# A pipelined transformer layer on one core: another order of work on the DMA queue, on TensorE, ScalarE and VectorE

**Trace summary.** How to read it: one execution, slowest core, us unless ns; L and a number is a source line. 1 busy time by engine, 2 the same in 40 slices (tenths; PEclk the granted TensorE clock), 3 DMA queues, 4 the chain that set the end, 5 groups by cost and what they waited for, 6 DMA issues and landing times.

```text
span 1456.7 us, 39837 instructions
## 1 busy us (share of the span) xinstructions
PE 1278.0 (88%) x15492; PEld 857.0 (59%) x15492; DVE 1026.5 (70%) x1740; ACT 718.3 (49%) x2795; POOL 213.6 (15%) x436
## 2 busy tenths in 40 slices
PE   2587428899999999999999999999999999999975
PEld 2465426666666666666666666666666666666632
DVE  7898576676767777777777777777777777777642
ACT  3353365553545555555555555555555555555510
POOL 1687100111111111111111111001111000111000
PEclk9999769999999999999999999999999999999987
DMA  5389441454555555555655555555555455565431
GB/s 200 89 217 264 124 130 31 93 105 81 110 110 109 111 109 111 109 110 109 110 110 110 104 105 109 103 97 104 107 107 104 101 99 107 110 110 95 81 80 51
DMA packets 339131, 161.25 MB, mean 111 GB/s; under 512 B 303504, under 2 KB 322064, under 8 KB 338976
## 3 DMA queue, kind: packets, MB, share of 16 engines
q1 hardware_dynamic: 338976, 158.84, 52.5%
HBM read 49.75 MB, written 33.55 MB: 57 GB/s over the span
## 4 chain that ended last, share of the span: by engine, by line
PE 32%; DVE 22%; SPq 12%; DMA 12%; ACT 12%; issue 8%; POOL 1%; DVEq 0%; ACTq 0%; POOLq 0%
PE ps L537 17%; PE ps L524 13%; DMA arena<-arena 11%; ACT arena L783 8%; DVE arena L1136 5%; SPq L416 4%; SPq L393 3%; SPq L346 2%; DVE arena L1048 2%; DVE arena L1170 2%; SPq L367 2%; DVE arena L1145 1%; PE ps L472 1%; DVE arena L1164 1%; DVE stage L1188 1%
## 5 line engine op out<-in xcount | busy, mean ns | idle before, releaser
L783 ACT ACTIVATE arena<-arena 128x64 f32<-128x64 f32 x1024 | 339.8, 333 | 37.6 <-DVE arena L1145 37.6
L537 PE MATMUL ps<-arena,wqkv_s 128*128 128x128 f16 x6144 | 357.3, 220 | 0.1
L537 PEld LDWEIGHTS ps<-arena,wqkv_s 128*128 128x128 f16 x6144 | 351.3, 99 | 0.9 <-issue 0.3
L524 PE MATMUL ps<-wo_s,arena 128*128 128x512 f16 x1536 | 336.7, 379 | 1.8 <-DVE arena L1048 1.8
L524 PEld LDWEIGHTS ps<-wo_s,arena 128*128 128x128 f16 x1536 | 150.2, 98 | 183.1 <-issue 2.1
L524 PE MATMUL ps<-wb_s,arena 128*128 128x512 f16 x768 | 176.6, 388 | 32.0 <-DMA arena<-arena 32.0
L854 POOL TENSOR_SCALAR arena<-arena 128x1 f32<-128x1 f32 x64 | 37.3, 583 | 1109.5 <-DVE arena L1222 899.5
L783 ACT ACTIVATION_READ_ACCUMULATOR arena<-arena 128x1 f32 x1024 | 191.4, 187 | 0.0
L717 ACT ACTIVATE arena<-ps 128x512 f16<-128x512 f32 x128 | 76.4, 597 | 212.9 <-PE ps L537 187.7
L524 PE MATMUL ps<-wa_s,arena 128*128 128x512 f16 x768 | 179.8, 385 | 0.0
L1048 DVE TENSOR_TENSOR arena<-ps,arena 128x512 f16<-128x512 f32 x128 | 85.2, 686 | 116.3 <-ACT arena L717 116.3
(11 more groups left out here) (152 smaller groups left out, 1385.0 us busy)
## 6 DMA issues: line engine op xcount, KB each, us to landing
arena<-h_rows SPq DMA_DIRECT2D x64, 512.0 KB, 4.4
h_rows<-arena SPq DMA_DIRECT2D x64, 256.0 KB, 4.3
out_rows<-arena SPq DMA_DIRECT2D x32, 512.0 KB, 3.5
stage<-in_L_attn_Wqkv SPq DMA_DIRECT2D x1, 4352.0 KB, 13.8
stage<-in_L_attn_Wo SPq DMA_DIRECT2D x8, 512.0 KB, 5.7
arena<-in_x SPq DMA_DIRECT2D x16, 128.0 KB, 4.5
wb_s<-in_L_ffn_A_w SPq DMA_DIRECT2D x1, 2048.0 KB, 19.3
stage<-in_L_ffn_B_w SPq DMA_DIRECT2D x1, 2048.0 KB, 8.5
```

The source lines that it names most:

```text
L524: mm = pe.matmul(dst, xt[:, s, k, :], w[:, ws, k, cols], start=(k == 0 and n == 0), stop=(k == ktiles - 1 and n == 2))
L537: mm = pe.matmul(bank[BANK_OF[user]][:, (m % 4) * P:(m % 4 + 1) * P], wqkv_s[:, ws, k, m * P:(m + 1) * P], x1T[:, s, k, :], start=(k == 0 ...
L783: ins = act.activation(v, v, ACT.Exp, bias=nmax[:, h:h + 1], accum_out=ssum[:, h:h + 1])
```

**Starting point.**

| | before |
|---|---|
| median of 3 runs | 1455.93 us (1452.51 to 1461.55) |
| profiled execution, its own time | 1458.52 us |
| its span | 1456.7 us |
| granted TensorE clock, mean | 0.971 |
| TensorE (PE) busy | 1278.0 us, 88% |
| VectorE (DVE) busy | 1026.5 us, 70% |
| ScalarE (ACT) busy | 718.3 us, 49% |
| GpSimd (POOL) busy | 213.6 us, 15% |
| 16 DMA engines, queue of SyncE | 52.5% |

**Reference program.**

```python
# x is C: (64 images, 64, 64, 2); h comes out as 64 images x 64 rows x 1024
def tok(A_abslog, A_phase, C, L):           # H = N = 64, L = 1024
    A = exp(A_abslog + 1j * A_phase)
    dtA = log(A)
    Cc = (C[..., 0] + 1j * C[..., 1]) * (A - 1) / dtA
    K = exp(dtA[:, :, None] * arange(L))
    return 2 * einsum('chn,hnl->chl', Cc, K).real

def attn(x, Wqkv, Wo):                      # 32 heads of 32, one k and one v for all
    qkv = x @ Wqkv                          # 1024 -> 1024 + 32 + 32
    scores = einsum('bqhd,bkd->bhqk', q, k) * 32 ** -0.5
    scores = where(causal, scores + alibi, -1e30)
    probs = softmax(scores)
    return einsum('bhqk,bkd->bqhd', probs, v).reshape(B, S, H) @ Wo

def ffn(x, A_w, B_w, Wq_w, keys):           # 64 experts of rank 8, top 16
    s = (x @ Wq_w.T) @ keys.T               # 64 scores a row
    gate = softmax over the 16 largest of s, 0 elsewhere
    z = (x @ A_w.T).reshape(..., 64, 8) * gate[..., None]
    return z.reshape(..., 512) @ B_w.T * 2

h = tok(A_abslog, A_phase, x, 1024)
h = h + attn(layernorm(h), Wqkv, Wo)
h = h + ffn(layernorm(h), A_w, B_w, Wq_w, keys)
```

**Modification.** On the DMA queue the transpose of the gated rows (zT) is issued ahead of that of x1, and the first half of the probabilities ahead of the load of `h_res` and its two waits; ScalarE makes the high half of the first probabilities after 8 of the second 16 heads' exponentials, no longer after all of them. In step 32, the last with "proj", all engines do attend and o ahead of the neighbour's router, z and f. TensorE's hardware loop now turns between z and o: its first pass begins with the tail of step 4, and each of its 12 passes ends with the head of the step after. The order of TensorE's matmuls in the other steps stays.

```diff
--- before.py
+++ after.py
@@ -105,6 +105,24 @@
             body(2 * j + odd, odd, lambda part: True)
     for i in range(STEADY[1], LAST + 1):
         body(i, i % 2, lambda part, i=i: has(part, i))
+
+
+def steps_turned(eng, head, tail):
+
+    def whole(i):
+        head(i, i % 2, lambda part, i=i: has(part, i))
+        tail(i, i % 2, lambda part, i=i: has(part, i))
+
+    for i in range(FIRST, STEADY[0]):
+        whole(i)
+    head(STEADY[0], STEADY[0] % 2, lambda part: True)
+    with eng.Fori(STEADY[0] // 2, STEADY[1] // 2 - 1) as j:
+        for odd in range(2):
+            tail(2 * j + odd, odd, lambda part: True)
+            head(2 * j + odd + 1, 1 - odd, lambda part: True)
+    tail(STEADY[1] - 2, STEADY[1] % 2, lambda part: True)
+    for i in range(STEADY[1] - 1, LAST + 1):
+        whole(i)
 
 
 def vit_layer(nc, x, abslog, phase, wqkv, wo, aw, bw, wq, keys,
@@ -384,6 +402,13 @@
                         filled(sp, "z", i - 1)
                     apart(sp)
                     sp.dma_start_transpose(x2T.rearrange("p s k t -> p (s k) t"), x_rows).then_inc(x2_turned, 16)
+                if on("ffn"):
+                    wait(sp, z_lo, i - 1)
+                    apart(sp)
+                    if not isinstance(i, int) or i > 2:
+                        filled(sp, "f_1", i - 1)
+                    apart(sp)
+                    sp.dma_start_transpose(zT.rearrange("p s k t -> p (s k) t"), z_rows).then_inc(z_turned, 16)
                 if on("next"):
                     wait(sp, x1_lo, i + 2)
                     apart(sp)
@@ -393,21 +418,15 @@
                     sp.dma_start_transpose(x1T.rearrange("p s k t -> p (s k) t"), x_rows).then_inc(x1_turned, 16)
                     if not isinstance(i, int) or i + 2 < TILES:
                         load(h_in, i + 2, h_loaded)
-                if on("ffn"):
-                    wait(sp, z_lo, i - 1)
-                    apart(sp)
-                    if not isinstance(i, int) or i > 2:
-                        filled(sp, "f_1", i - 1)
-                    apart(sp)
-                    sp.dma_start_transpose(zT.rearrange("p s k t -> p (s k) t"), z_rows).then_inc(z_turned, 16)
                 if on("attn"):
-                    if on("proj"):
-                        emptied(sp, "o_0", i)
-                        apart(sp)
-                        emptied(sp, "o_1", i)
-                        apart(sp)
-                    load(h_res, i, hres_loaded)
                     for p in range(2):
+                        if p == 1:
+                            if on("proj"):
+                                emptied(sp, "o_0", i)
+                                apart(sp)
+                                emptied(sp, "o_1", i)
+                                apart(sp)
+                            load(h_res, i, hres_loaded)
                         wait(sp, probs_lo, 2 * i + p + 1)
                         apart(sp)
                         if on("proj"):
@@ -575,7 +594,17 @@
                                            start=(m == 0), stop=(m == 2))
                 fill(f"a_{p}", i, mm)
 
-            def step(i, odd, on):
+            def project(i):
+
+                if isinstance(i, int) and i == 1:
+                    pe.wait_ge(wo_lo, WO_PARTS)
+                emptied(pe, "a_1", i)
+                take_bank(pe, "o_0", i)
+                fill("o_0", i, product(bank["wide1"], attT, wo_s, KT, slice(0, HALF)))
+                take_bank(pe, "o_1", i)
+                fill("o_1", i, product(bank["wide2"], attT, wo_s, KT, slice(HALF, HID)))
+
+            def head(i, odd, on):
                 if isinstance(i, int) and i == 0:
                     pe.wait_ge(wqkv_lo, KT)
                     pe.wait_ge(router_lo, 1)
@@ -610,6 +639,11 @@
                     for n in (6, 7):
                         prepare(KT + n)
                     pe.wait_ge(prep_free, len(PREPS))
+                last = isinstance(i, int) and i == TILES
+                if last:
+                    attend(i, 0, odd)
+                    attend(i, 1, odd)
+                    project(i)
                 if on("ffn"):
                     wait(pe, x2_turned, 16 * (i - 1))
                     take_bank(pe, "r", i)
@@ -621,19 +655,15 @@
                 if on("attn"):
                     scores(i, 0)
                     scores(i, 1)
-                if on("proj"):
+                if on("proj") and not last:
                     attend(i, 0, odd)
                     attend(i, 1, odd)
                 if on("ffn"):
                     fill("z", i, product_part(bank["wide0"], x2T, wa_s, KT, slice(0, BOT), 2, KT))
-                if on("proj"):
-                    if isinstance(i, int) and i == 1:
-                        pe.wait_ge(wo_lo, WO_PARTS)
-                    emptied(pe, "a_1", i)
-                    take_bank(pe, "o_0", i)
-                    fill("o_0", i, product(bank["wide1"], attT, wo_s, KT, slice(0, HALF)))
-                    take_bank(pe, "o_1", i)
-                    fill("o_1", i, product(bank["wide2"], attT, wo_s, KT, slice(HALF, HID)))
+
+            def tail(i, odd, on):
+                if on("proj") and not (isinstance(i, int) and i == TILES):
+                    project(i)
                 if on("ffn"):
                     wait(pe, z_turned, 16 * (i - 1))
                     take_bank(pe, "f_0", i)
@@ -641,7 +671,7 @@
                     take_bank(pe, "f_1", i)
                     fill("f_1", i, product(bank["sc3"], zT, wb_s, ZT, slice(HALF, HID)))
 
-            steps(pe, step)
+            steps_turned(pe, head, tail)
 
 
         @block.scalar
@@ -768,17 +798,31 @@
                     elif on("attn"):
                         wait(act, x1_turned, 16 * (i + 1))
                     act.activation(x_rows[:, 0:HID], xn1, cp).then_inc(x1_hi, 1)
+                last = isinstance(i, int) and i == TILES
+                if last:
+                    for p in range(2):
+                        hi(f"a_{p}", i, halves(attT, 4 * p, 4), a_hi)
                 if on("ffn"):
                     wait(act, route, 8 * (i - 2) + 6)
                     act.activation(r_exp, r_exp, ACT.Exp).then_inc(route_exp, 1)
-                if on("proj"):
+                if on("proj") and not last:
                     for p in range(2):
                         hi(f"a_{p}", i, halves(attT, 4 * p, 4), a_hi)
 
+                def high_probs(p):
+
+                    if isinstance(i, int) and i == 0:
+                        act.wait_ge(wo_lo, WO_PARTS)
+                    wait(act, probs_ready, 2 * i + p + 1)
+                    wait(act, probs_turned[p], 16 * i)
+                    act.activation(p_rows[:, p, 0, :], probs[:, p * HP:(p + 1) * HP], cp).then_inc(probs_hi, 1)
+
                 def exps(n):
 
                     wait(act, max_ready, 2 * i + n + 1)
                     for h in range(n * 16, (n + 1) * 16):
+                        if h == 24:
+                            high_probs(0)
                         v = probs[:, h * SEQ:(h + 1) * SEQ]
                         ins = act.activation(v, v, ACT.Exp, bias=nmax[:, h:h + 1], accum_out=ssum[:, h:h + 1])
                     ins.then_inc(exps_done, 1)
@@ -791,12 +835,7 @@
                     act.activation(z_rows[:, 0:BOT], zg, cp).then_inc(z_hi, 1)
                 if on("attn"):
                     exps(1)
-                    if isinstance(i, int) and i == 0:
-                        act.wait_ge(wo_lo, WO_PARTS)
-                    for p in range(2):
-                        wait(act, probs_ready, 2 * i + p + 1)
-                        wait(act, probs_turned[p], 16 * i)
-                        act.activation(p_rows[:, p, 0, :], probs[:, p * HP:(p + 1) * HP], cp).then_inc(probs_hi, 1)
+                    high_probs(1)
 
             steps(act, step)
 
@@ -1102,6 +1141,37 @@
                 if isinstance(i, int) and i == 0:
                     split_wo(2)
                     split_wo(3)
+                def middle(n):
+
+                    user = f"o_{n}"
+                    filled(dve, user, i)
+                    cols = slice(n * HALF, (n + 1) * HALF)
+                    dve.scalar_tensor_tensor(h_mid[1 - odd][:, cols], bank[BANK_OF[user]], c_proj, h_res[:, cols],
+                                             ALU.mult, ALU.add).then_inc(free[BANK_OF[user]], 1)
+                    emptied(dve, user, i)
+                    dve.bn_stats(bn[:, 1, 6 * n:6 * n + 6], h_mid[1 - odd][:, cols]).then_inc(stats2, 1)
+
+                def low_attention():
+
+                    for p in range(2):
+                        lo(f"a_{p}", i, attT, 4 * p, 4, a_hi, 2 * (i - 1) + p + 1)
+
+                def project(n):
+
+                    if n == 0:
+                        wait(dve, hres_loaded, 16 * i)
+                        wait(dve, out_stored, 16 * (i - 2))
+                    middle(n)
+                    if n == 1:
+                        wait(dve, stats2, 2 * i)
+                        apart(dve)
```

(35 more changed lines are left out.)

**Estimate beforehand.** TensorE was taken to bound the loop, standing still only for DMA transposes; 1455.9 less 28 us in the loop and 1 us at the end gave 1427 us, predicted as 1428 us, range 1415 to 1447.

**After the run.** Change in run time: -2.8%.

| | before | after |
|---|---|---|
| median | 1456.92 us (4 runs, 1452.51 to 1461.55) | 1417.64 us (4 runs, 1413.60 to 1419.49) |
| ratio | | 0.9723 (95% interval 0.9693 to 0.9753) |
| span of the profiled execution | 1456.7 us | 1414.3 us |
| granted TensorE clock, mean | 0.971 | 0.966 |

The kernel became 39 us faster. The page of the kernel after: the busy time of TensorE, the chain that ended last by engine, and the f matmuls (busy, mean ns of one, idle before them).

What follows compares the result with a forecast made beforehand.

Steps and rivals of the forecast that it cites:

- TensorE's waits on transposes are what the change can take: Loop over tiles: TensorE is the bound, so VectorE or ScalarE changes count only through its 24.0 us of transpose waits.
- The wait before f goes, and moving the probabilities covers the waits before r: Loop: zT lands at about 819.9, before o ends at 821.2; x2T going some 2 us earlier covers the remaining waits.
- forecast 4: DMA queue in the loop: the first transpose of probabilities moves forward by some 4 us.
- forecast 2: DMA queue in the loop: the transpose of x2 can go some 2 us earlier.
- The turn of the loop counts as zero: TensorE's loop turn moves; no row shows its cost in either place, so it was counted as zero.
- the 13 for which the prediction priced a dear turn: Turn between z and o costs TensorE 1 to 2 us in 13 passes; part of 1473 us case; slower by over 1%: 0.06.
- 3% is the ceiling in the loop: Loop, 500 to 1300 us: waits for DMA transposes are 3.0% of the stretch, the most the change can gain there.
- a term of 28 us for steps 0 to 31: About 190 to 1365 us: 3.0% is 35 us, counted as 28 us since some waits may come back elsewhere.
- A net gain of 1 us at the end: End: last o starts up to 8 us earlier, less about 7 us of work standing bare, net gain 1 us.
- 7 us forecast: End: z's gating, its transpose and the attention output copies, formerly hidden by z and o, stand bare, about 7 us.
- the forecast 8 us earlier: End of the kernel: the last o starts up to 8 us earlier.

**Why the prediction was right in the sum and wrong in some of its steps.**

The kernel was forecast at 1428 us and ran at 1417.6 us, 39 us faster than before. **The main cause** is that TensorE's waits for transposes in the loop over tiles are gone. They were 24.0 us of 800 us before and have no row after; a step went from 37.46 to 35.99 us, 36.6 us over 25 steps. Three parts of the change made this together: on the DMA queue the transpose of the gated rows (zT) ahead of that of the next normalised rows (x1T), the first probabilities ahead of the load of the residual rows, and the turn of TensorE's hardware loop between z and o. (r are the router's matmuls, z and f the first and the second product of the experts, o the output projection; the next step begins with k and v behind f.) Alone, the first gave 11 us, the second cost 6 us, and the third gave nothing (ratio 1.0006). The change with only the turn in its old place, ahead of k and v, gave 24 us (1433.4 us against 1457.8 us).

1. **TensorE's waits on transposes are what the change can take: right.** TensorE's busy time stayed at 1276 to 1278 us, and the time came from its idle time.

2. **"The wait before f goes, and moving the probabilities covers the waits before r": right, but only because both were moved.** The shifts were sized well: the first transpose of probabilities goes 4.5 us earlier in its step (forecast 4) and that of x2, which r waits for, 2.3 us (forecast 2). But the prediction added the waits up, as if each could be had alone. It overlooked that a step before was bounded by two chains of nearly equal length. One is TensorE's work from r to f with the wait for zT in between. The other goes from r over scores, exponentials, the transposes of probabilities, the output store and the transpose of x2 to the next r: 801.67 to 839.30 us in the timeline, 37.6 us, about the step itself. With zT first alone the wait moved from f to r: before f it fell from 16.5 to 0.0 us, before r it rose from 7.4 to 19.2 us, and a step took 37.08 us. With the probabilities first alone the waits before f stayed, 23.4 us in 21 times.

3. **"The turn of the loop counts as zero": wrong, and without effect on the sum by luck.** Putting the turn back ahead of k and v in the otherwise finished kernel gave 1433.4 us against 1417.6 us, with 16.0 us of waits between 500 and 1300 us that no semaphore ends, always at the first matmuls after the turn. The turn moved alone, in the order before, was worth nothing, as it was free in its old place: a packet of 0.02 MB on the DMA queue "instruction" crossed engines that had stood idle since 859 us, 2.4 us after the start of f, and k and v could follow f without a gap. The change itself puts the transposes of probabilities where that packet comes; in the kernel with the turn put back it came 4.2 to 4.5 us after the start of f, and k and v, 2.7 to 2.9 us behind it, missed the end of f (5.3 us) by 1.7 to 1.8 us. The new place between z and o is free again: the engines are idle there, and the packet comes 2.8 us ahead of o. What shows the cause is the run with the turn ahead of k, v and these transposes cut to an eighth: the packet came at 2.4 to 2.5 us again, the waits fell from 16.0 to 0.6 us and the time to 1413.0 us. So two terms were left out which happened to cancel, a cost of about 15 us made by one part of the change and the same amount given back by another. (The turned loop has 12 passes, and not the 13 for which the prediction priced a dear turn.) The Trainium skill has a rule for this in "Runtime: NRT & Kernel Launch", section "Instruction fetch mechanics": a taken branch to a page outside the two at hand needs a fetch by DMA before the engine can go on. The traces agree, with the 0.02 MB packets and the waits of up to 1.9 us at the turn. The Trainium skill's page "Advanced Engine Details and Errata", section "Control Flow Timing", gives about 108 ns for a compare-and-branch, which for 11 turns would be an estimate of 1.2 us; measured were 19.5 us over 11 turns in the kernel with the turn put back, so here it is not the branch that costs but the wait for the code.

4. **"3% is the ceiling in the loop", and a term of 28 us for steps 0 to 31: too small.** The 25 steps from 6 to 31 gained 36.6 us, 3.9% of their time, and steps 0 to 6 another 11.3 us. A wait costs more than its length. Without it, f starts 0.16 us before the recorded end of o (835.41 against 835.57 us); with it, that overlap is lost as well. With 32 waits in 21.4 steps this is an estimate of 0.24 us a step beside the 1.12 us of the waits, 1.36 of the 1.47 us measured. And in step 3 a wait of 3.20 us was followed by f matmuls in part at 1.2 GHz, 8.13 us for 5.34, another 2.8 us that no row of waits counts.

5. **"A net gain of 1 us at the end", by attention output and o ahead of r, z and f in step 32: not there, and the new order costs time.** From step 31 to the end it was 98.9 us before and 99.6 us after, less of a difference than profiles of one order show among themselves (97.5 to 99.8 us). The bare gating was foreseen (5.49 us of wait and 1.42 us for the copies, against 7 us forecast), and o even started by more than the forecast 8 us earlier (36.6 against 50.2 us after the mark of step 31, the one transpose of k that TensorE makes in it). Not foreseen was that o and f then run in part at 1.2 GHz, 12.82 instead of 10.52 us and 7.49 instead of 5.34 us, nor that the old order gains too once the probabilities come sooner (its r starts at 38.9 instead of 41.1 us after the mark). With the old order of step 32 in the otherwise same kernel the end takes 95.4 us, and the kernel ran at 1408.7 us.

That the time fell in the forecast range is thus owed in part to errors that cancelled: the term for the steps too small (28 us against 48), the term for the end too good, and the turn's price and its remedy both left out. Another 4.8 us were lost in the profiled runs up to step 0, where the change does nothing.

**What to carry to other kernels.**

A wait that is seen in a pipelined loop is not the price of what it waits for. Follow the chain once round the loop, from a point in one step to the same point in the next, and compare it with the step; if two chains are about equal, shortening one moves the wait to the other. Where a loop turns on an engine that never waits, look at what the DMA engines do at that moment, and turn the loop where they are idle. And when work is reordered at the drain of a pipeline, count what the old order had hidden, with the clock after the new gap.

**What the runs showed of the hardware that was not expected.**

- The code behind a loop's turn comes as packets of 0.02 MB on the same 16 DMA engines as the data, and where TensorE stood for one, its next matmuls started 2.6 to 2.9 us after the packet. Among the transposes of probabilities the packet was about 2 us late and TensorE stood 1.6 us on average (16.0 us in 10 waits, up to 1.9 us); with idle engines it did not stand at all. With the transposes cut to an eighth the packet was in time though the engines were 72% busy around it (902 to 904 us), which points at these transposes, and not at traffic of any kind.
- A stop has a tail: the 3.20 us wait in step 3 was followed by a granted clock of 0.64 over the next 7.9 us, and the 5.49 us wait in step 32 by one of 0.71 over 7.5 us, while waits of 0.6 to 1.3 us before f left its matmuls at 5.35 us and the clock at 1.00.
